# Key norms of a cross attention from a quadratic form of the context rows

**Profile.** One profiled execution on the slowest core, in us unless ns is written; L12 is line 12 of the kernel. 1 busy time (PEld: TensorE's weight loads), 2 busy tenths in 40 slices (PEclk: granted clock), 3 DMA queues, 4 the chain that ended last, 5 costly groups with the idle time before them and its releaser, 6 DMA issues.

```text
span 1756.7 us, 22542 instructions
## 1 busy us (share of the span) xinstructions
PE 1676.2 (95%) x8608; PEld 1133.4 (65%) x8608; DVE 995.3 (57%) x1693; ACT 447.6 (25%) x896; POOL 60.3 (3%) x75
## 2 busy tenths in 40 slices
PE   8999889999999999999999999899999999999996
PEld 4455444466767566777677776565667778677774
DVE  2234322358888537667666766443276666766654
ACT  1311111134242311132023213221122333223320
POOL 0000010000000000000000000000100011000100
PEclk9999999999999999999999999999999999999998
DMA  9155640146767251121222213160211211212033
GB/s 352 60 186 169 215 162 1 37 184 266 280 268 281 109 198 43 49 90 43 63 76 66 66 54 114 51 245 23 92 51 52 78 56 52 78 48 91 27 165 139
DMA packets 68826, 205.34 MB, mean 117 GB/s; under 512 B 4120, under 2 KB 52248, under 8 KB 52768
## 3 DMA queue, kind: packets, MB, share of 16 engines
q1 hardware_dynamic: 32800, 186.66, 29.4%
q10 hardware_dynamic: 35968, 17.83, 3.4%
HBM read 188.42 MB, written 16.06 MB: 116 GB/s over the span
## 4 chain that ended last, share of the span: by engine, by line
PE 81%; DVE 10%; ACT 4%; issue 4%; ACTq 1%; POOL 0%; DVEq 0%; POOLq 0%
PE wide L246 13%; PE bank L246 12%; PE wide L2121 12%; PE wide L2180 10%; PE bank L297 7%; PE wide L297 4%; PE wide L1138 4%; PE bank L1190 3%; PE bank L1751 3%; DVE mem L2365 3%; PE bank L239 3%; ACT mem L2286 2%; PE bank L598 1%; PE bank L1170 1%; PE wide L239 1%
## 5 line engine op out<-in xcount | busy, mean ns | idle before, releaser
L246 PE MATMUL bank<-mem 128*128 128x128 f32 (+2 forms) x1576 | 315.2, 356 | 7.2 <-ACT mem L234 5.6
L246 PEld LDWEIGHTS bank<-mem 128*128 128x128 f32 x1576 | 211.3, 194 | 100.3 <-issue 90.3
L246 PE MATMUL wide<-mem 128*128 128x128 f32 (+2 forms) x1360 | 259.9, 344 | 1.7 <-ACT mem L234 1.1
L2180 PE MATMUL wide<-mem 128*128 128x129 f32 x2048 | 247.5, 276 | 6.9 <-ACT mem L2286 6.9
L2180 PEld LDWEIGHTS wide<-mem 128*128 128x128 f32 x2048 | 237.2, 192 | 19.4 <-ACT mem L2286 9.7
L2121 PE MATMUL wide<-mem 128*128 128x512 f32 x512 | 243.3, 600 | 4.3 <-issue 2.4
L246 PEld LDWEIGHTS wide<-mem 128*128 128x128 f32 x1360 | 186.2, 192 | 89.6 <-issue 84.9
L2339 DVE TENSOR_TENSOR mem<-wide,mem 128x512 f32<-128x512 f32 x256 | 176.4, 691 | 115.1 <-PE wide L2121 112.4
L2365 DVE TENSOR_TENSOR mem<-mem 128x2048 f32<-128x2048 f32 (+1 forms) x80 | 144.0, 1858 | 52.0 <-ACT mem L2280 52.0
L297 PE MATMUL bank<-mem 128*128 128x512 f32 (+1 forms) x344 | 148.7, 579 | 3.9 <-issue 3.9
L2121 PEld LDWEIGHTS wide<-mem 128*128 128x128 f32 x512 | 86.8, 190 | 95.3 <-issue 56.8
(11 more groups left out here) (292 smaller groups left out, 1482.1 us busy)
## 6 DMA issues: line engine op xcount, KB each, us to landing
mem<-in_l1a SPq DMA_DIRECT2D x16, 2048.0 KB, 7.4
mem<-in_l1a SPq DMA_DIRECT2D x8, 2560.0 KB, 8.7
mem<-in_l2x SPq DMA_DIRECT2D x16, 1024.0 KB, 5.0
mem<-in_l3x SPq DMA_DIRECT2D x16, 1024.0 KB, 4.9
mem<-in_l0a SPq DMA_DIRECT2D x8, 1536.0 KB, 6.3
mem<-in_l0a SPq DMA_DIRECT2D x8, 1024.0 KB, 5.0
l2x_values<-mem ACTq DMA_DIRECT2D x32, 256.0 KB, 2.4
mem<-scan_cs SPq DMA_DIRECT2D x8, 1024.0 KB, 6.9
```

Source lines behind the costliest of these rows:

```text
L246: last = pe.matmul(out[:, 0:n], src[:, o, :], w[:, o, :], start=start and o == 0, stop=stop and o == DC - 1)
L2180: last = pe.matmul(k.ps(2 + h // 2)[:, h % 2 * (P + 1):(h % 2 + 1) * (P + 1)], self.probsT[:, c:c + P], self.values[:, t, :], start=t == 0 ...
```

**Timings so far.**

| what | value |
|---|---|
| median of three runs | 1761.32 us (1760.25 to 1762.34) |
| time of the profiled execution | 1758.48 us |
| span of its profile | 1756.7 us |
| TensorE matmul, busy over the span | 1676.2 us (95%) |
| VectorE, busy | 995.3 us (57%) |
| ScalarE, busy | 447.6 us (25%) |
| GpSimd, busy | 60.3 us (3%) |
| TensorE busy from 237.40 to 304.20 us (the 16 key tiles and what lies between) | 64.28 of 66.80 us |
| VectorE busy in that stretch | 14.86 us |
| ScalarE busy in that stretch | 12.12 us |
| granted TensorE clock in that stretch | 1.00 of full speed |

**Computes.**

```python
def rmsnorm(x, w):
    var = jnp.mean(x * x, axis=-1, keepdims=True)
    return x * jax.lax.rsqrt(var + 1e-6) * w

features_n = rmsnorm(features, fn_w)            # features: the 2048 context rows
Q = text @ Wq_w.T + Wq_b                        # text: layernorm(x), 128 x 512
K = features_n @ Wk_w.T + Wk_b                  # 2048 x 512
Q = rmsnorm(Q, qn_w)
K = rmsnorm(K, kn_w)
scores = Q @ K.T / sqrt(512)
attended = softmax(scores) @ features_n
```

**Patch.** With S the scaled key weights (`wk`, context features by key features), the squared norm of a key row is `rf^2 c S S' c' + 2 rf c S b + b b'`, with c the raw context row, rf its norm factor and b the bias. The new kernel computes the symmetric matrix `S S'` once (`form`), as four row blocks from the diagonal rightwards, doubles what lies right of the diagonal blocks and keeps nothing left of them. It also computes `2 S b` once, on every partition (`line`), and `b b'` (`bk_ssq`). Each of the 16 tiles is then multiplied with `form` in matmuls of 512, 384, 256 and 128 columns. VectorE scales the result by rf and adds `line`, multiplies it with the context rows `ctxN` and sums; two short operations behind the last tile finish the norms. ScalarE no longer squares the tiles; it copies `form` and `line` out of PSUM. The layer norm's transposes and the query projection now stand ahead of the tiles, and the queries' two later steps come after tiles 2 and 5 in place of 5 and 7.

```diff
@@ -755,12 +755,12 @@
         super().__init__(k)
         keys = []
         for t in range(KT):
-            keys += [(f"k{t}", "45"[t % 2])] + (LN_EVENTS if t == 1 else []) + [(f"ksq{t}", "k_squares")]
+            keys += [(f"k{t}", "45"[t % 2]), (f"ksq{t}", "k_squares")]
         keys += [("k_var", "k_var"), ("k_rs", "k_rstd"), ("key_scale", "key_scale")]
         rows_ = [(f"ra{c}", "4") for c in range(DC)] + [(f"rb{c}", "5") for c in range(DC)]
         self.y = self.p = Phase(k, [("load_pack", "load_pack0"), ("f_ssq", "ctx_squares"), ("f_var", "k_var"), ("f_rs", "k_rstd"), ("wk", "wk_scaled"),
                                     ("bkT", "6"), ("q", "6"), ("q_var", "k_var"), ("q_rs", "k_rstd"), ("qT", "6"), ("q2T", "6"), ("c", "6")]
-                                + [(f"wkn{c}", str(c)) for c in range(DC)] + keys + rows_
+                                + [(f"wkn{c}", str(c)) for c in range(DC)] + [(f"form{c}", str(c)) for c in range(DC)] + LN_EVENTS + [("line", "5")] + keys + rows_
                                 + [(f"s{c}", str(c)) for c in range(DC)] + [("a0", "6"), ("a1", "7"), ("shift", "shift"), ("exp", "l1x_exp"),
                                 ("t0", "4"), ("t1", "5"), ("t2", "4"), ("t3", "5"), ("y", "7")])
         k.ahead.host(self.p, "a0", [20])
@@ -775,13 +775,15 @@
         self.junk = w[:, 9216:9728]
         stage = k.area("weights", 9216)
         self.probsT = heads(stage[:, 0:2048], KT)
-        self.rows = [stage[:, 2048 + 512 * j:2560 + 512 * j] for j in range(4)]
+        self.rows = [stage[:, 2048 + 512 * j:2560 + 512 * j] for j in range(2)]
+        self.line, self.waste = stage[:, 3072:3584], stage[:, 3584:4096]
+        self.form = self.wk
         s = k.small
         self.rf, self.k_ssq, self.rk, self.rfk = (s[:, 16 * j:16 * j + 16] for j in range(4))
         self.q_ssq, self.rq, self.m, self.sum, self.inv, self.nb, self.c, self.rqs = (s[:, 64 + j:65 + j] for j in range(8))
         self.qk, self.m4 = s[:, 72:76], s[:, 76:80]
         self.f_ssq = s[:, 80:96]
-        self.bkc = s[:, 96:100]
+        self.bkc, self.bk_ssq = s[:, 96:100], s[:, 100:101]
         self.scale = float(D) ** -0.5
 
     def sp(self, sp):
@@ -815,20 +817,34 @@
             for o in range(DC):
                 last = pe.transpose(k.ps(c)[:, o * P:(o + 1) * P], self.wk[:, o, c * P:(c + 1) * P], k.ident)
             last.then_inc(p.fill(f"wkn{c}"), 1)
+        for c in range(DC):
+            pe.wait_ge(*p.drained(f"wkn{c}"))
+        for i in range(DC):
+            pe.wait_ge(*p.room(f"form{i}"))
+            for c in range(DC):
+                last = pe.matmul(k.ps(i)[:, i * P:D], self.wkn[:, c, i * P:(i + 1) * P], self.wkn[:, c, i * P:D], start=c == 0, stop=c == DC - 1)
+            last.then_inc(p.fill(f"form{i}"), 1)
+        self.ln_pe(pe, p)
+        pe.wait_ge(*p.drained("bkT"))
+        pe.wait_ge(*p.room("line"))
+        for c in range(DC):
+            last = pe.matmul(k.ps(5), self.bkc[:, c:c + 1].broadcast_to([P, P]), self.wkn[:, c, :], start=c == 0, stop=c == DC - 1)
+        last.then_inc(p.fill("line"), 1)
+        pe.wait_ge(*p.drained("ln"))
+        pe.wait_ge(*p.room("q"))
+        self.project(pe, k.ps(6), self.wq, D).then_inc(p.fill("q"), 1)
         pe.wait_ge(*context_loaded(k))
+        for i in range(DC):
+            pe.wait_ge(*p.drained(f"form{i}"))
         for t in range(KT):
             pe.wait_ge(*p.room(f"k{t}"))
-            self.project(pe, k.ps(4 + t % 2), self.wk, D, src=k.ctxT[:, :, t * P:(t + 1) * P]).then_inc(p.fill(f"k{t}"), 1)
-            if t == 1:
-                self.ln_pe(pe, p)
-            if t == 3:
-                pe.wait_ge(*p.drained("ln"))
-                pe.wait_ge(*p.room("q"))
-                self.project(pe, k.ps(6), self.wq, D).then_inc(p.fill("q"), 1)
-            if t == 5:
+            for i in range(DC):
+                last = pe.matmul(k.ps(4 + t % 2)[:, i * P:D], k.ctxT[:, i, t * P:(t + 1) * P], self.form[:, i, i * P:D], start=i == 0, stop=i == DC - 1)
+            last.then_inc(p.fill(f"k{t}"), 1)
+            if t == 2:
                 pe.wait_ge(*p.drained("q"))
                 self.turn(pe, k.ps(6), self.q, DC).then_inc(p.fill("qT"), 1)
-            if t == 7:
+            if t == 5:
                 self.pe_second(pe)
         pe.wait_ge(*p.drained("q2T"))
         for c in range(DC):
@@ -857,7 +873,6 @@
             for o in range(DC):
                 last = pe.matmul(k.ps(6)[:, j * P:(j + 1) * P], self.wkn[:, o, j * P:(j + 1) * P], self.qT[:, o * P:(o + 1) * P], start=o == 0, stop=o == DC - 1)
         last.then_inc(p.fill("q2T"), 1)
-        pe.wait_ge(*p.drained("bkT"))
         pe.wait_ge(*p.room("c"))
         for o in range(DC):
             last = pe.matmul(k.ps(6)[:, 0:1], self.qT[:, o * P:(o + 1) * P], self.bkc[:, o:o + 1], start=o == 0, stop=o == DC - 1)
@@ -891,11 +906,15 @@
         for c in range(DC):
             act.wait_ge(*p.filled(f"wkn{c}"))
             act.activation(self.wkn[:, c, :], k.ps(c), ACT.Copy).then_inc(p.drain(f"wkn{c}"), 1)
-        for t in range(KT):
-            if t == 2:
-                self.ln_act(act, p)
-            act.wait_ge(*p.drained(f"k{t}"))
-            act.activation(self.rows[t % 4], self.rows[t % 4], ACT.Square, accum_out=self.k_ssq[:, t:t + 1]).then_inc(p.mark(f"ksq{t}"), 1)
+        for i in range(DC):
+            act.wait_ge(*p.filled(f"form{i}"))
+            own, rest = slice(i * P, (i + 1) * P), slice((i + 1) * P, D)
+            if i < DC - 1:
+                act.activation(self.form[:, i, rest], k.ps(i)[:, rest], ACT.Copy, scale=2.0)
+            act.activation(self.form[:, i, own], k.ps(i)[:, own], ACT.Copy).then_inc(p.drain(f"form{i}"), 1)
+        self.ln_act(act, p)
+        act.wait_ge(*p.filled("line"))
+        act.activation(self.line, k.ps(5), ACT.Copy, scale=2.0).then_inc(p.drain("line"), 1)
         for c in range(DC):
             s = slice(512 * c, 512 * c + 512)
             act.wait_ge(*p.filled(f"ra{c}"))
@@ -919,19 +938,24 @@
         v.wait_ge(*p.done("f_ssq"))
         v.tensor_scalar(self.f_ssq, self.f_ssq, 1.0 / D, 1e-6, ALU.mult, ALU.add).then_inc(p.mark("f_var"), 1)
         self.ln_dve(v, p)
+        k.link(v.tensor_tensor_reduce(out=self.waste, in0=self.bk, in1=self.bk, scale=1.0, scalar=0.0,
+                                      op0=ALU.mult, op1=ALU.add, accum_out=self.bk_ssq))
         v.wait_ge(*p.done("f_rs"))
+        self.dve_queries(v)
+        v.wait_ge(*p.drained("line"))
         for t in range(KT):
-            if t >= 4:
-                v.wait_ge(*p.done(f"ksq{t - 4}"))
             v.wait_ge(*p.filled(f"k{t}"))
-            v.scalar_tensor_tensor(out=self.rows[t % 4], in0=k.ps(4 + t % 2), scalar=self.rf[:, t:t + 1], in1=self.bk,
+            v.scalar_tensor_tensor(out=self.rows[t % 2], in0=k.ps(4 + t % 2), scalar=self.rf[:, t:t + 1], in1=self.line,
                                    op0=ALU.mult, op1=ALU.add).then_inc(p.drain(f"k{t}"), 1)
-            if t == 3:
-                self.dve_queries(v)
-            if t == 5:
+            v.wait_ge(*p.drained(f"k{t}"))
+            if t > 0:
+                v.wait_ge(*p.done(f"ksq{t - 1}"))
+            v.tensor_tensor_reduce(out=self.waste, in0=self.rows[t % 2], in1=k.ctxN[:, t, :], scale=1.0, scalar=0.0,
+                                   op0=ALU.mult, op1=ALU.add, accum_out=self.k_ssq[:, t:t + 1]).then_inc(p.mark(f"ksq{t}"), 1)
+            if t == 2:
                 v.wait_ge(*p.filled("qT"))
                 v.tensor_tensor(heads(self.qT, DC), heads(k.ps(6), DC), per_head(self.qk, P), ALU.mult).then_inc(p.drain("qT"), 1)
-            if t == 7:
+            if t == 5:
                 v.wait_ge(*p.filled("q2T"))
                 v.tensor_copy(self.q2T, k.ps(6)).then_inc(p.drain("q2T"), 1)
                 v.wait_ge(*p.filled("c"))
@@ -939,6 +963,8 @@
                 v.wait_ge(*p.done("q_rs"))
                 v.tensor_scalar(self.rqs, self.rq, self.scale, None, ALU.mult)
         v.wait_ge(*p.done(f"ksq{KT - 1}"))
+        k.link(v.tensor_tensor(self.k_ssq, self.k_ssq, self.rf, ALU.mult))
+        k.link(v.tensor_scalar(self.k_ssq, self.k_ssq, self.bk_ssq, 0.0, ALU.add, ALU.max))
         v.tensor_scalar(self.k_ssq, self.k_ssq, 1.0 / D, 1e-6, ALU.mult, ALU.add).then_inc(p.mark("k_var"), 1)
         v.wait_ge(*p.done("k_rs"))
         v.tensor_tensor(self.rfk, self.rf, self.rk, ALU.mult).then_inc(p.mark("key_scale"), 1)
```

**Predicted.** The prediction took TensorE to bound the kernel where the change acts. Its terms, -20.5 - 1.6 + 8.7 + 3.45 + 0.7 + 0.4, summed to -8.9 us, for 1752.4 us, range 1749.5 to 1756.5 us.

**Effect.** The edit hardly moved the run time (-0.49%).

The changed kernel took 1753.20 us (median of five runs, 1750.24 to 1754.74) against 1761.32 us before (five runs, 1759.92 to 1762.34). The ratio is 0.9951 with a 95% interval of 0.9938 to 0.9964, so the change saves 6.3 to 10.9 us, about 8.1 by the medians. The profiled execution took 1752.45 us with a span of 1750.7 us.

The account below looks back on a forecast made before the run.

Parts of the forecast that it names:

- 16 tiles, from 3.45 us to 2.17 us each: Key tiles on TensorE: falling from 2048 to 1280 columns a tile, sixteen tiles save 20.5 us.
- TensorE's wait for the layer norm's copy is covered: On TensorE, the 1.64 us wait for the layer norm's copy goes, because the line's matmuls now cover it.
- building the matrix: On TensorE's path, the form adds 16 matmuls of the same widths, four tiles' worth or 8.7 us.
- the bias line: On TensorE's path, computing the line adds 3.45 us.
- wait for the last copy of the turned weights: Before the form, TensorE must wait for the last copy, which ends about 0.7 us after its transposes.
- more small operations behind the last tile: Behind the last tile, VectorE does two small operations more, adding 0.4 us.
- the stage: From GpSimd's power for the context norms to that for the key norms; the forecast terms sum to -8.9 us.
- Time goes by columns even for the narrowest matmul: In the key tiles, 128-column matmuls take 0.23 us against 0.215 us for a quarter of 0.86 us, nearly by columns.
- VectorE does not set the pace: In the key tiles, VectorE needs about 1.55 us a tile, under TensorE's 2.17 us.
- The gain carries to the end: Behind the stage nothing waits for a transfer on the chain, so the gain should carry to the end.
- Narrow matmuls or VectorE's two operations could have held a tile at 3.45 us: Strongest way to a slower kernel: tiles save nothing, additions of about 11 us remain, for 1772.5 us; chance of slower 0.02.

**Why the prediction was right, and where it wasn't exact.**

The change replaces the projection of 2048 context rows, used only for the norms of the keys, by a product with a symmetric matrix of which only the upper block triangle is kept. The kernel went from 1761.32 to 1753.20 us; 1752.4 us was forecast, with 1749.5 to 1756.5 as the range.

**The main cause is the columns that TensorE streams for a tile, 1280 in place of 2048, in a stretch that it bounds.** With the narrow tiles put into the old kernel alone, and nothing else of the change (a kernel that leaves out part of the norms and is run for its time only), the stage fell from 70.23 to 49.82 us and the kernel to 1739.29 us. With all of the change, but with full-width tiles and a full-width matrix, it took 1780.17 us, slower than before. In the changed kernel the tiles save 20.7 us; most of that is paid back for what makes the narrow tiles possible, and 8.64 us remain in the stage.

| step of the prediction | forecast | measured |
|---|---|---|
| 16 tiles, from 3.45 us to 2.17 us each | -20.5 us | -20.7 us (55.33 to 34.64) |
| TensorE's wait for the layer norm's copy is covered | -1.6 us | -1.6 us |
| building the matrix | +8.7 us | +8.87 us |
| the bias line | +3.45 us | +3.44 us |
| wait for the last copy of the turned weights | +0.7 us | +1.05 us |
| more small operations behind the last tile | +0.4 us | +0.39 us |
| the waits in the queries' two steps between the tiles | nothing | -0.07 us |
| the stage | -8.9 us | -8.64 us |

The misses of single terms (0.2 us on the tiles, 0.2 on the matrix, 0.35 on the wait for the copy) are small and partly cancel.

- *Time goes by columns even for the narrowest matmul.* Right. Ten tiles took 21.70 us, 2.17 us each as forecast. A float32 matmul shows as two entries in these profiles. 32 entries of 128 columns take 3.59 us, 112.2 ns each, where a quarter of a 512-column entry (27.59 us for 64, 431.1 ns) is 107.8 ns; the surcharge is 4.4 ns an entry.
- *VectorE does not set the pace.* Right: its two dependent operations take 1.5 us of a tile's 2.16, and it waits the remaining 0.67 us for TensorE.
- *The copy of the turned weights costs 0.7 us.* Undersized. The copy ended 0.8 us after the transposes (238.65 against 237.84 us), and TensorE began another 0.25 us later. The trace of the kernel before already had the 0.8 us (238.19 against 237.40 us), which was read as 0.7.
- *The new order hides TensorE's wait of 1.6 us for the layer norm's copy, behind the bias line's matmuls.* Right, and the cover is what counts: with the order alone put into the old kernel TensorE waited 2.47 us for the normalised rows and 0.69 us for their copy, and the kernel took 1765.87 us, slower than before.
- *The gain carries to the end, as no transfer stands on the chain behind the stage.* Right, though the two profiles alone seem to say otherwise, and the prediction had no term for what parts them. No transfer stands on the chain behind the stage in either trace of the changed kernel. But the profiled execution of the changed kernel ended only 6.0 us ahead of before, with 8.2 us in hand at the end of the stage, since TensorE's clock was granted at half from 399 to 405.7 us, on the path, after TensorE had stood idle for 2.98 us. The same kernel in another execution ran that stretch at full clock (3.70 us for 5.92) and had its slow stretches elsewhere. So it is scatter between executions, of the size of the runs' own spread (1750.24 to 1754.74 us), and no cost that was shown to belong to the change. By medians 8.1 us arrived; among executions with the same mean granted clock (0.985, 0.986 or 0.987 of full speed; twenty in all) the changed kernel was 8.4 to 8.8 us faster by medians, which is about what the stage lost. That the forecast came within 0.8 us of the median is in part luck, as executions of one kernel differ by more than that.
- *Narrow matmuls or VectorE's two operations could have held a tile at 3.45 us, for 1772.5 us.* Neither did. The added terms alone sum to 11.65 us, which is 1773.0 us, and if narrow matmuls had been the cause, the matrix would have cost more too. The kernel with full-width tiles and matrix shows about what that would have been: 1780.17 us, of which 5.1 us are its full matrix (13.97 us for 8.87).

**What to carry to other kernels.**

Where an engine is busy all through a stretch (64.28 of 66.80 us here) and the operations released behind it have slack, count its columns before and after, and add what the preparation costs on the same engine; that gave the stage within 0.3 us. Rewriting the norm as a quadratic form paid here only because the blocks under the diagonal were left out: over full width the stage took 16.9 us more than with the projection it replaced. Put matmuls that don't need the copy behind a transpose whose copy is awaited; moving such a wait without cover made it 3.2 us out of 1.6.

**What the runs showed of the hardware.**

The granted clock falls to half for 3.4 to 6.7 us at places that differ between executions of one kernel, and one on TensorE's path costs time: 8 entries of 128 columns took 1.97 us for 1.09, and the 8 of 512 columns behind them 5.92 us for 3.70. The whole time goes with the mean granted clock: in twelve executions of the changed kernel from 1757.24 us at 0.983 to 1749.69 us at 0.988. Idle time came before the falls that were looked at (2.50 us before the one at 384.3 us in the kernel before, 2.98 us before the one at 399 us in the changed one), but idle time of 2.51 us at the same place in one execution of the changed kernel was followed by none, and 2.50 us there in another execution of it by a fall again (0.52 of full speed from 382.1 to 385.4 us). TensorE's timeline at that place, first of the kernel before, then of the first of those two:

```profile
383.79 1.44 PE L1155 MATMUL bank<-mem 128*128 128x128 f32 x8 [2.50 <-ACT mem L307]
```

```profile
375.61 1.07 PE L1181 MATMUL bank<-mem 128*128 128x128 f32 x8 [2.51 <-ACT mem L307]
```

The Trainium skill, page "TensorE: Matmul & The Clock Gate", section "What's actually happening", says that how many matmuls run slow varies from run to run of one kernel; the two traces of the changed kernel agree: the same eight entries took 5.92 us in one and 3.70 us in the other, and 1452.9 and 1449.2 us lie behind the same stage. A difference of 2 us between two single profiles of this program is therefore no evidence on a change: the stage has to be compared stretch by stretch, and the whole by medians or at the same mean granted clock.
